# LayerNorm sums taken with VectorE's additions, centred squares on ScalarE, and 1/std of layer 1 folded into W1

**Trace summary.** How to read it: one execution, slowest core, us unless ns; L and a number is a source line. 1 busy time by engine, 2 the same in 40 slices (tenths; PEclk the granted TensorE clock), 3 DMA queues, 4 the chain that set the end, 5 groups by cost and what they waited for, 6 DMA issues and landing times.

```text
span 1200.0 us, 20652 instructions
## 1 busy us (share of the span) xinstructions
PE 1182.4 (99%) x6178; PEld 1006.4 (84%) x6178; DVE 1088.8 (91%) x2981; ACT 703.0 (59%) x1450; POOL 740.4 (62%) x1568
## 2 busy tenths in 40 slices
PE   9999999999999999999999999999999999999995
PEld 8888888888888888888888888888888888888873
DVE  5489999999999999999999999999999999999986
ACT  6556556656556566556556556566556565556553
POOL 2456566566566666666665666665666665656656
PEclk9999999999999999999999999999999999999997
DMA  7112223222222222232232223222222222222111
GB/s 232 60 55 95 81 88 97 89 87 90 80 90 96 88 90 92 76 97 98 80 97 88 73 96 97 84 93 88 78 90 98 88 89 88 82 87 97 56 60 61
DMA packets 58142, 106.51 MB, mean 89 GB/s; under 512 B 6576, under 2 KB 6704, under 8 KB 58032
## 3 DMA queue, kind: packets, MB, share of 16 engines
q1 hardware_dynamic: 58032, 105.21, 26.9%
HBM read 71.63 MB, written 33.55 MB: 88 GB/s over the span
## 4 chain that ended last, share of the span: by engine, by line
PE 94%; POOL 2%; DMA 2%; issue 1%; DVE 1%; ACT 0%; SPq 0%; POOLq 0%; DVEq 0%
PE v_ps L376 29%; PE hu_ps L362 19%; PE s_ps L416 15%; PE hu_ps L366 12%; PE kv_ps L405 7%; PE l_ps L431 7%; PE s_ps L396 2%; PE s_ps L442 1%; PE s_ps L447 1%; DMA xt<-xt_dram 1%; DMA work<-w_grav_dram 1%; POOL rstd L1010 0%; POOL x L1017 0%; PE s_ps L350 0%; POOL rstd L1002 0%
## 5 line engine op out<-in xcount | busy, mean ns | idle before, releaser
L376 PE MATMUL v_ps<-vo_w,ht 128*128 128x512 f32 x1512 | 378.2, 399 | 0.0
L376 PEld LDWEIGHTS v_ps<-vo_w,ht 128*128 128x128 f32 x1512 | 274.7, 188 | 53.6
L362 PE MATMUL hu_ps<-ht,u_hi 128*128 128x512 f32 x1016 | 274.4, 392 | 0.0
L362 PEld LDWEIGHTS hu_ps<-ht,u_hi 128*128 128x128 f32 x1016 | 182.9, 189 | 31.3
L416 PEld LDWEIGHTS s_ps<-hu,ht 128*128 128x128 f32 x1512 | 198.0, 191 | 9.8
L416 PE MATMUL s_ps<-hu,ht 128*128 128x256 f32 x1512 | 201.0, 283 | 0.0
L581 ACT ACTIVATE hu<-hu_ps 128x512 fp32r<-128x512 f32 x248 | 148.0, 597 | 79.1 <-PE hu_ps L366 79.1
L366 PE MATMUL hu_ps<-ht,u_lo 128*128 128x512 f32 x635 | 186.1, 390 | 0.0
L964 POOL TENSOR_SCALAR var_eps<-moments 128x2 f32<-128x2 f32 (+1 forms) x122 | 28.0, 230 | 252.3 <-DVE moments L772 252.3
L680 DVE TENSOR_TENSOR hu<-hu_ps,hu 128x512 fp32r<-128x512 f32 x254 | 170.6, 672 | 3.5 <-ACT hu L557 3.1
L930 POOL TENSOR_TENSOR ht<-xt,ht 128x512 fp32r<-128x512 f32 x128 | 169.7, 1338 | 3.6 <-DVE hu L680 3.6
(11 more groups left out here) (168 smaller groups left out, 2021.3 us busy)
## 6 DMA issues: line engine op xcount, KB each, us to landing
xt<-xt_dram SPq DMA_DIRECT2D x128, 256.0 KB, 3.0
xn<-x_dram SPq DMA_DIRECT2D x128, 256.0 KB, 2.8
out_dram<-rows SPq DMA_DIRECT2D x128, 256.0 KB, 2.0
xt<-w_lang_dram SPq DMA_DIRECT2D x4, 256.0 KB, 3.7
work<-w_grav_dram SPq DMA_DIRECT2D x1, 1024.0 KB, 8.0
xn<-w_v_dram SPq DMA_DIRECT2D x1, 1024.0 KB, 10.2
rows<-w_ot_dram SPq DMA_DIRECT2D x1, 1024.0 KB, 12.4
bias<-bias_dram SPq DMA_DIRECT2D x1, 256.0 KB, 9.7
```

Source lines behind the costliest of these rows:

```text
L362: pe.matmul(ps[:, :], u_hi[:, kind, d, c, :], ht[:, 0, (m // C) % 2, d, :, :], start=(d == 0), stop=False)
L376: mm = pe.matmul(v_bank(m)[:, :], ht[:, a, (m // GROUP) % 2, c, m % GROUP, :], vo_w[:, b, c, :], start=(c == 0 and (a, b) == VALUE_PASSES[0]),
```

**Old kernel.**

| | before |
| --- | --- |
| median of three runs | 1201.24 us |
| profiled execution | 1201.82 us |
| its span | 1200.0 us |
| TensorE matmuls busy | 1182.4 us (99%) |
| TensorE weight loads busy | 1006.4 us (84%) |
| VectorE busy | 1088.8 us (91%) |
| ScalarE busy | 703.0 us (59%) |
| GpSimd busy | 740.4 us (62%) |
| mean granted TensorE clock | 0.993 |
| chain that ended last, TensorE's share | 94% |

**Reference program.**

```python
def gnn(h, causal_mask, W_lang, W_grav, W_V, W_O, gate_logit, log_sigma):
    z_l, z_g, v = (einsum('bnd,ed->bne', h, W) for W in (W_lang, W_grav, W_V))
    zn = z_l / maximum(norm(z_l, axis=-1, keepdims=True), EPS)
    A_l = maximum(einsum('bnd,bmd->bnm', zn, zn), 0.0) * not_eye
    sq = sum(z_g * z_g, axis=-1, keepdims=True)
    d2 = maximum(sq + swapaxes(sq, -1, -2) - 2.0 * einsum('bnd,bmd->bnm', z_g, z_g), 0.0)
    A_g = exp(-d2 / (2.0 * sigma * sigma)) * not_eye
    K = w_l * row_stochastic_causal(A_l, causal_mask) + (1.0 - w_l) * row_stochastic_causal(A_g, causal_mask)
    return einsum('bne,de->bnd', einsum('bnm,bmd->bnd', K, v), W_O)

x = layernorm(x + gnn(x, adj, ...))                       # layer 0
x = layernorm(x + einsum('bnf,nm->bmf', x, adj * adj) + bias)   # layer 1
```

**Modification.** The additions `add_x` and `add_bias` also give the row sums (`accum_out`); GpSimd makes -mean of them, ScalarE sums centred squares (Square with -mean as bias). Layer 1 gets rows that are only centred, and a copy of W1 whose rows are scaled by 1/std of the graph, split anew in each round (`w1s`). The doubling of ht's low part goes from ScalarE to VectorE. `add_x` moves from the end of a round to the start of the next, and GpSimd's splits of ht move to the next round, ahead of `norms`. The last graphs keep the old form.

```diff
...
         VALUE_PASSES = ((0, 0), (0, 1), (1, 2))
 
         END = B - GROUP
+        LN1, LN2 = range(END - 2), range(END - 3)
         spare_f32 = xt[:, :].rearrange("p c n -> p (c n)")
         end_p = [spare_f32[:, k * 2 * P:(k + 1) * 2 * P] for k in range(2)]
         end_down = spare_f32[:, 4 * P:5 * P]
...
                 project(m + C, k, hu_ps[k])
 
             def aggregate(g):
+                weight = w1
                 pe.wait_ge(x1_lo, g + 1)
+                if g < END - 2:
+                    weight = w1s
+                    pe.wait_ge(w1s_lo, g + 1)
                 if g >= 1:
                     pe.wait_ge(res2_set, g)
                 for a, b in PASSES:
-                    mm = pe.matmul(l1_ps[:, :], w1[:, a, :], x1[:, b, g % 2, :],
+                    mm = pe.matmul(l1_ps[:, :], weight[:, a, :], x1[:, b, g % 2, :],
                                    start=(a, b) == PASSES[0], stop=(a, b) == PASSES[-1])
                 mm.then_inc(l1_mm, 1)
...
                                bias=exp_bias[:, g % 2:g % 2 + 1]).then_inc(gauss_exp, 1)
 
             def x1_high(g):
-                act.wait_ge(x1_set, g + 1)
+                act.wait_ge(x1_set, g - END + 3)
                 act.activation(x1[:, 0, g % 2, :], x1f[:, :], ACT.Copy).then_inc(x1_hi, 1)
+
+            def centred_high(g):
+                act.wait_ge(mean1_set, g + 1)
+                act.activation(x1[:, 0, g % 2, :], res1[:, :], ACT.Identity,
+                               bias=neg_mean[:, g % 2, 0:1]).then_inc(x1_hi, 1)
+
+            def square_1(g):
+                if g >= 2:
+                    act.wait_ge(square2_set, g - 1)
+                act.activation(x1f[:, :], res1[:, :], ACT.Square, bias=neg_mean[:, g % 2, 0:1],
+                               accum_out=squares[:, g % 2, 0:1]).then_inc(square1_set, 1)
+
+            def square_2(g):
+                act.wait_ge(mean2_set, g + 1)
+                act.wait_ge(square1_set, g + 2)
+                act.activation(x1f[:, :], res2[:, g % 2, :], ACT.Square, bias=neg_mean[:, (g + 1) % 2, 1:2],
+                               accum_out=squares[:, (g + 1) % 2, 1:2]).then_inc(square2_set, 1)
+
+            def w1s_high(g):
+                act.wait_ge(rstd_set, g + 1)
+                act.activation(w1s[:, 0, :], w1f[:, 1, :], ACT.Copy, scale=rstd[:, g % 2, 0:1]).then_inc(w1s_hi, 1)
 
             def k_mix(g):
                 act.wait_ge(coef_set, g + 1)
...
                 act.activation(kmix[:, :], edges[:, g % 2, 0, :], ACT.Copy, scale=coef[:, g % 2, 0:1]).then_inc(mix_l, 1)
 
             for m in range(END):
+                if m - 2 in LN1:
+                    centred_high(m - 2)
                 p_copy(m)
                 v_high(m)
+                if m - 2 in LN1:
+                    square_1(m - 2)
                 hu_high(m, 0)
                 lower(m)
                 if m >= 4:
                     y_out(m - 4)
-                for q in twice(m):
-                    double_lo(q)
-                split_next(m, 0)
                 hu_high(m, 1)
                 if m >= 1:
                     kt_high(m - 1)
+                if m - 3 in LN2:
+                    square_2(m - 3)
+                distance_exp(m)
+                split_next(m, 0)
                 split_next(m, 1)
-                distance_exp(m)
+                if m - 2 in LN1:
+                    w1s_high(m - 2)
                 split_next(m, 2)
                 split_next(m, 3)
-                if m >= 2:
-                    x1_high(m - 2)
 
             v_high(END)
             y_out(END - 4)
...
             dve.wait_ge(gate_ops, 4)
             for k in range(2):
                 dve.tensor_scalar(share[:, k, 1:2], w_l, -1.0, 1.0, ALU.mult, ALU.add).then_inc(gate_ops, 1)
+            for q in range(C):
+                _, (_, lo) = raw_chunk(q)
+                dve.wait_ge(ht_lo, q + 1)
+                dve.tensor_scalar(lo, lo.bitcast(F32), 2.0, None, ALU.mult).then_inc(ht_two, 1)
             split_product(2)
             for m in range(C):
                 for k in range(2):
...
 
             def add_bias(g):
                 dve.wait_ge(l1_mm, g + 1)
+                if g in LN2:
+                    dve.scalar_tensor_tensor(res2[:, g % 2, :], l1_ps[:, :], 1.0, bias[:, :], ALU.mult, ALU.add,
+                                             accum_out=sums[:, (g + 1) % 2, 1:2]).then_inc(res2_set, 1)
+                    return
                 if g + 3 >= B:
                     dve.wait_ge(y_set, g - 1)
                 dve.tensor_tensor(res2[:, g % 2, :], l1_ps[:, :], bias[:, :], ALU.add).then_inc(res2_set, 1)
...
 
             def add_x(g):
                 dve.wait_ge(kv_mm, g + 1)
-                if g >= 1:
-                    dve.wait_ge(x1_set, g)
+                if g - 1 in LN1:
+                    dve.wait_ge(x1_lo, g)
+                    dve.wait_ge(square1_set, g)
+                elif g >= 1:
+                    dve.wait_ge(x1_set, g - END + 2)
                 dve.wait_ge(xn_in[g % GROUP], 16 * (g // GROUP + 1))
+                if g in LN1:
+                    dve.scalar_tensor_tensor(res1[:, :], kv_ps[:, :], 1.0, xn[:, g % GROUP, :], ALU.mult, ALU.add,
+                                             accum_out=sums[:, g % 2, 0:1]).then_inc(res1_set, 1)
+                    return
                 dve.tensor_tensor(res1[:, :], kv_ps[:, :], xn[:, g % GROUP, :], ALU.add).then_inc(res1_set, 1)
+
+            def centred_low(g):
+                dve.wait_ge(x1_hi, g + 1)
+                dve.scalar_tensor_tensor(x1[:, 1, g % 2, :], res1[:, :], neg_mean[:, g % 2, 0:1],
+                                         x1[:, 0, g % 2, :].bitcast(F32), ALU.add, ALU.subtract).then_inc(x1_lo, 1)
+
+            def w1s_low(g):
+                dve.wait_ge(w1s_hi, g + 1)
+                dve.scalar_tensor_tensor(w1s[:, 1, :], w1f[:, 1, :], rstd[:, g % 2, 0:1],
+                                         w1s[:, 0, :].bitcast(F32), ALU.mult, ALU.subtract).then_inc(w1s_lo, 1)
+
+            def double_lo(m):
+                _, (_, lo) = raw_chunk(m)
+                dve.wait_ge(ht_lo, m + 1)
+                dve.tensor_scalar(lo, lo.bitcast(F32), 2.0, None, ALU.mult).then_inc(ht_two, 1)
 
             def x1_low(g):
                 dve.wait_ge(x1_hi, g + 1)
...
                 dve.bn_stats(stats[:, 0, :], res1[:, :]).then_inc(stats1, 1)
 
             for m in range(END):
+                if m >= 2:
+                    add_x(m - 2)
                 diagonals(m)
+                if m - 2 in LN1:
+                    centred_low(m - 2)
                 if m >= 1:
                     k_mix(m - 1)
                 v_low(m)
...
                     k_full(m - 1)
                 if m >= 3:
                     add_bias(m - 3)
-                if m >= 2:
-                    mean_1(m - 2)
                 hu_low(m, 0)
-                if m >= 3:
-                    mean_2(m - 3)
+                for q in twice(m):
+                    double_lo(q)
                 norm_row(m)
                 if m >= 1:
                     kt_low(m - 1)
                 l_edges(m)
                 hu_low(m, 1)
-                if m >= 2:
-                    normal_1(m - 2)
                 g_edges(m)
-                if m >= 1:
-                    add_x(m - 1)
-                if m >= 2:
-                    x1_low(m - 2)
-                if m >= 1:
-                    spread_1(m - 1)
-
+                if m - 2 in LN1:
+                    w1s_low(m - 2)
+
+            add_x(END - 2)
+            spread_1(END - 2)
             k_mix(END - 1)
             diagonals(END)
             k_full(END - 1)
...
                 pool.tensor_scalar(exp_bias[:, p:p + 1], neg_half_sq[:, p:p + 1], inv_s2, None,
                                    ALU.mult).then_inc(bias_set, 1)
 
+            def negate_mean_1(g):
+                pool.wait_ge(res1_set, g + 1)
+                pool.tensor_scalar(neg_mean[:, g % 2, 0:1], sums[:, g % 2, 0:1], -1.0 / D, None, ALU.mult).then_inc(mean1_set, 1)
+
+            def negate_mean_2(g):
+                p = (g + 1) % 2
+                pool.wait_ge(res2_set, g + 1)
+                pool.tensor_scalar(neg_mean[:, p, 1:2], sums[:, p, 1:2], -1.0 / D, None, ALU.mult).then_inc(mean2_set, 1)
+
             def deviations(m):
                 p = m % 2
-                a, b = (0 if m <= B + 1 else 1), (2 if m >= 3 else 1)
-                pool.wait_ge(ident_set, 1)
-                if m <= B + 1:
-                    pool.wait_ge(moments1, m - 1)
+                a, b = 0, (2 if m >= 3 else 1)
+                pool.wait_ge(square1_set, m - 1)
                 if m >= 3:
-                    pool.wait_ge(moments2, m - 2)
-                pool.tensor_scalar(var_eps[:, p, a:b], moments[:, p, a:b, 1], LN_EPS, None, ALU.add).then_inc(var_set, 1)
+                    pool.wait_ge(square2_set, m - 2)
```

(38 more changed lines are left out.)

**Outcome.** Slower: a run takes 1.7% more time than it did.

| | before | after |
| --- | --- | --- |
| median | 1201.4 us (4 runs) | 1222.24 us (1221.68 to 1222.84, 4 runs) |
| ratio to before | | 1.0174, 95% interval 1.0156 to 1.0192 |
| profiled execution, its span | 1201.82, 1200.0 us | 1222.35, 1220.6 us |

A forecast was written before the change was run, and what follows sets the result against it. TensorE was taken to bound the kernel at 8.96 us a graph; VectorE's freed 1.2 to 1.9 us lies off the path, so the steady part moves by nothing and the drain by a microsecond at most: 1201.5 us, range 1199.0 to 1206.0.

The forecast's parts named there:

- TensorE bounds the kernel: From 64 to 1130 us TensorE's matmuls are busy for 1066.00 of 1066.00 us, 8.96 us a graph; the change leaves its instructions alone.
- 1.2 to 1.9 us set free: VectorE's round: 2.98 us of work out and 1.05 to 1.77 in, none of it on the path.
- the doubling of ht: On VectorE, new work per graph: a pass like the normalization, so 0.55 to 1.27 us.
- two splits that hold up inv_norm in 30 rounds: Slack overrun by 0.3 us in each of 30 rounds: 9 us, giving 1210.5 us; chance of slower 0.21 in all.
- about 0.6 us remains: Slack before TensorE: in rounds with two ht splits inv_norm ends near 649.2 and is wanted at 649.8.
- The rival that fell: ScalarE's scores copy behind the centred half: late mean overruns the slack; copy near 646.4, not 646.14; slower in all 0.21.

**Why the prediction was wrong.**

The forecast was 1201.5 us (1199.0 to 1206.0), with no change as the likeliest case; measured were 1222.24 us, 20.8 more than before.

**The main cause.** In 30 rounds, one in four, GpSimd runs two splits of ht (each makes the low part of one 128 x 512 chunk) ahead of inv_norm, the row factors that it computes from the diagonal of the scores. In the changed kernel inv_norm, and kmat, which VectorE makes, then reach TensorE's transposes late, because the splits start later in the round and VectorE and GpSimd hold each other up beside them (the second diagonal of the scores took 1.38 us in place of 0.29). Such a round lasts 9.63 us in the mean, the others 8.97: 30 times 0.66 is 19.8 of the 20.8 us. Spreading the same splits over all rounds, one in each, left inv_norm in time and brought the kernel to 1202.28 us (before: 1201.29).

**What held.** TensorE bounds the kernel, and relieving VectorE gives nothing back: its busy time from 64 to 1130 us fell from 1000.42 to 769.25 us, or 8.42 to 6.60 us a round (rounds of 8.97 and, in the mean, 9.14 us), inside the forecast of 1.2 to 1.9 us set free; and with one split in every round, where inv_norm is in time, the kernel took the time of before within about a microsecond. That the 1.82 us fell inside was partly luck: the doubling of ht took 0.41 us, where 0.55 to 1.27 was allowed, and the held second diagonal took 0.56 us in the mean in place of 0.28. The prediction also named the way in which it could fail, two splits that hold up inv_norm in 30 rounds, but sized it at 0.3 us a round; it was 0.66.

**The step that failed: "about 0.6 us remains".** This was the slack left to inv_norm. The forecast put its end, in a round with two splits, 4.49 us behind the start of the addition on kv and TensorE's need at 5.09. The need was right (633.38 - 628.27 = 5.11 us); the end came at 5.45. The 0.96 us too few are, by the traces (VectorE held means that an instruction of it stands until GpSimd's split is done):
- 0.27: the mean, which GpSimd makes ahead of the splits, was ready 1.31 us behind the addition, not 1.04, as GpSimd's shift in front of it ended 1.02 us behind the addition and not 0.77;
- 0.32: VectorE's second diagonal (`near`, for which the chain of inv_norm waits) was held until the splits had ended (1.38 us in place of 0.29), and sq_floor, the first step of inv_norm, started that much behind them;
- 0.36: sq_floor took 0.58 us in place of 0.22, beside VectorE's centred low part (`centred_low`, which stands behind the diagonal).

Gaps and slightly shorter splits cancel to 0.01.

kmat, which VectorE makes behind the same held diagonal, was not priced at all. It added 0.20 us to the stall, and was itself ready 0.54 us too late (634.03 where TensorE could have used it at 633.49).

**Which of these was needed.** The durations in the sum were those of instructions that ran undisturbed.

- In the kernel before, moving the splits to the same place left 1201.18 us. The second diagonal was held there as well (1.37 us) and sq_floor waited 0.32 us for it, but the splits started 0.55 us earlier in the round, sq_floor took 0.22 us, and inv_norm had 0.17 us to spare. So the place and the held diagonal are not enough by themselves.
- In the changed kernel with the second diagonal reading PSUM in place of SBUF, and the centred low part behind kmat, the two splits stayed ahead of inv_norm, sq_floor took 0.22 us again, and the time was 1202.42 us. With the diagonal alone changed it was 1214.2 us: the diagonal fell to 0.28 us, but the centred low part was held for 1.57 us. So with the holds between VectorE and GpSimd out of the way the loss is gone. How much each hold costs by itself this does not show, as kmat also came ahead of the centred low part and the splits started 0.22 us earlier.
- The later start was not tested alone. By the terms above, an estimate, the two holds (0.32 and 0.36 us) just use up the 0.62 us of slack of inv_norm, and the later start makes the rest of its delay.

**The hold.** The second diagonal, with two inputs in SBUF, was held while GpSimd ran a split; with one input in PSUM it was not (1.38 against 0.28 us). The Trainium skill, "SBUF — State Buffer", section "Who interferes with whom", says the same: "A DVE instruction with two SBUF inputs contends with a GpSimd instruction that reads SBUF". This case's traces agree, with those two numbers. The same section of the Trainium skill adds that issue order decides who blocks; sq_floor, 0.58 us behind a started centred low part and 0.22 without one beside it, agrees with that too. Two inputs in SBUF are not the only case: the normalization of the kernel before, which reads one 128 x 512 tensor, took 1.50 us beside a split and 0.55 in rounds without one.

**The rival that fell.** The centred half, which waits for GpSimd's mean, stands ahead of the copy of the scores. With the copy put first, 0.54 us earlier in the round, the time stayed at 1219.99 us, about 2 us less than without.

**What stays open.** What the later start costs with the holds in place, and each hold without the others, was not measured. Putting the splits behind the steps of inv_norm gave 1265.97 us: inv_norm then ended 0.74 us before its transpose, but the second mean, which starts a longer chain, waited for the splits, and all rounds grew, to 9.3 us or more. Why the rounds grew there that do not follow two splits stays open.

**What to carry to other kernels.**

Before relying on half a microsecond of slack, price each step of the chain as it runs beside its new neighbours: a duration from rows where the other engine was quiet is a lower bound. The trace of before showed it already, with a normalization that took 0.55 us in rounds without splits and 1.50 beside one (start us, duration us):

```profile
400.62 2.73 POOL L930 TENSOR_TENSOR ht<-xt,ht 128x512 fp32r<-128x512 f32 x2
400.69 1.51 DVE L793 TENSOR_SCALAR work<-work,moments,rstd 128x512 f32<-128x512 f32 x1
402.12 1.38 DVE L798 SCALAR_TENSOR_TENSOR work<-gauss,mask 128x128 f32<-128x128 f32 x1
```

The last of them, 0.28 us in other rounds, ended 0.15 us behind the second split. Work in bursts on an engine that feeds a tight chain (two splits in one round of four) is better spread where the order allows it, and taking load off an engine that does not bound the kernel is worth nothing if the new order shortens the slack of one that does.

**What the hardware showed that was not expected.**

- VectorE got a turn between two GpSimd splits. With the diagonals started early, the first ended at about the middle of the pair (0.76 us, and 0.28 in the mean before the change), and the second stood for one split (1.38 us), not both.
- The hold acted on tiny instructions too, and on GpSimd's side: GpSimd's sq_floor, one element per partition, took 0.58 us beside a 128 x 512 pass of VectorE and 0.22 us otherwise.
- Doubling the low part of ht took VectorE 0.41 us in the mean, where ScalarE had taken 0.62.
